# First norm with feature halves added on VectorE, and attention keys on the other row half of TensorE's array

### Which function is being tuned?

```python
h = tok(x)                              # patches @ W_lin, class token, positions
h = h + attn0(layernorm(h))             # W_up, conv, silu, state scan over 37 steps, W_down
h = h + ffn0(layernorm(h))              # 8 experts (top 2) and a shared one
h = h + attn1(layernorm(h))             # the attention below
h = h + ffn1(layernorm(h))              # 8 experts, top 1

def layernorm(x):                       # over the 256 features
    m = mean(x); v = var(x)
    return (x - m) / sqrt(v + 1e-5)

def attn1(x):                           # 16 heads of 16, causal
    c_q, c_kv = x @ W_dq, x @ W_dkv     # 64 features each
    Q, K, V = c_q @ W_uq, c_kv @ W_uk, c_kv @ W_uv
    return softmax(mask(Q @ K.T / 4)) @ V @ W_o
```

### What does the change do?

In the first stage VectorE adds the two halves of the embedded tile (`dve_sum`) and of the squares (`dve_fold`), and TensorE's mean and variance each become one product instead of two. In the attention ScalarE copies the key and value half of the compressed tile to partitions 0 to 63 (`ck`), the key weights move to those partitions too, and the keys' products read both there; the queries' and values' products stay where they were.

```diff
+        ck = carve(CH)
...
-        HALVED = {"attn": 0, "moe1": NCH}
+        HALVED = {"scan": 0, "attn": NCH, "moe1": 2 * NCH}
...
         def dve_sum(dve, s, c, ready, n):
 
-            h = hF
+            h = hF0 if s == "scan" else hF
...
                 if on(1):
-                    pe.wait_ge(embedded, k * 2 + 4)
                     pe_mean(pe, ln, k - 1, 4)
...
             def keys(c):
                 pe.wait_ge(q_copied, c + 1)
+                pe.wait_ge(ckv_rep, c * 2 + 2)
                 for m in range(2):
-                    mm = nc.tensor.matmul(ps[:, 6 + m, 0:CH], w_u[64:128, m * P:(m + 1) * P],
-                                          cc[64:128, :], start=True, stop=True)
+                    mm = nc.tensor.matmul(ps[:, 6 + m, 0:CH], w_u[0:64, D + m * P:D + (m + 1) * P],
+                                          ck[0:64, :], start=True, stop=True)
...
-                pe.wait_ge(ckv_rep, c + 1)
+                pe.wait_ge(ckv_rep, c * 2 + 1)
...
-                                          w_u[64:128, D:2 * D], start=True, stop=True)
+                                          w_u[64:128, 0:D], start=True, stop=True)
...
                                      ACT.Copy).then_inc(ckv_rep, 1)
+                nc.scalar.activation(ck[0:64, :], cc[64:128, :], ACT.Copy).then_inc(ckv_rep, 1)
...
             def dve_embed(k, j, on):
                 if on(1):
                     dve_center(dve, ln, k - 1, 4)
+                    dve_fold(dve, ln, k - 1, 1 - j)
                 if on(0):
                     dve.wait_ge(embedded_ps, k + 1)
...
+                    dve_sum(dve, ln, k, embedded, k * 2 + 6)
                 if on(1):
                     dve_scale(dve, ln, k - 1, 1 - j)
...
-        "w_u": np.concatenate([np.concatenate([g["L1_attn_W_uq"], zero], axis=1),
-                               np.concatenate([g["L1_attn_W_uk"], g["L1_attn_W_uv"]], axis=1)]),
+        "w_u": np.concatenate([np.concatenate([g["L1_attn_W_uq"], g["L1_attn_W_uk"]], axis=1),
+                               np.concatenate([g["L1_attn_W_uv"], g["L1_attn_W_uv"]], axis=1)]),
```

More of the change, by code:

```diff
@@ L2515 @@
         assert pieces[n].shape == (P, w), (n, pieces[n].shape)
-    zero = np.zeros((64, D), np.float32)
     dense = {
```

### What did one profiled run look like?

How to read it: one execution, slowest core, us unless ns; L and a number is a source line. 1 busy time by engine, 2 the same in 40 slices (tenths; PEclk the granted TensorE clock), 3 DMA queues, 4 the chain that set the end, 5 groups by cost and what they waited for, 6 DMA issues and landing times.

```text
span 1038.0 us, 17750 instructions
## 1 busy us (share of the span) xinstructions
PE 901.6 (87%) x6073; PEld 605.3 (58%) x6073; DVE 680.6 (66%) x1174; ACT 501.9 (48%) x946; POOL 288.1 (28%) x357
## 2 busy tenths in 40 slices
PE   7997677778778886799899999989999999759996
PEld 5773443333333332446677777747766666449896
DVE  1543688899999989664455454437777778555553
ACT  1224767888999885234222222234444444334342
POOL 4932512323433422000000000034444442242222
PEclk9997869999999988899999999978999999779999
DMA  6274478764212213840321111000000000163331
GB/s 251 82 251 161 177 224 254 195 151 126 59 42 55 58 33 109 371 182 41 106 86 48 47 47 47 0 0 2 2 2 1 0 1 2 62 208 93 87 101 42
DMA packets 96407, 98.67 MB, mean 95 GB/s; under 512 B 64462, under 2 KB 81743, under 8 KB 94800
## 3 DMA queue, kind: packets, MB, share of 16 engines
q1 hardware_dynamic: 93600, 90.44, 27.9%
q0 software_dynamic: 2736, 7.30, 1.9%
HBM read 71.04 MB, written 39.18 MB: 106 GB/s over the span
## 4 chain that ended last, share of the span: by engine, by line
PE 60%; DVE 16%; issue 11%; ACT 6%; DMA 4%; SPq 2%; ACTq 0%; DVEq 0%; POOL 0%; POOLq 0%
PE ps L556 9%; PE ps L618 9%; DVE mem L2080 5%; PE ps L1114 4%; PE ps L1558 4%; PE ps L1569 4%; PE ps L1444 3%; PE ps L1378 3%; PE ps L1233 2%; DVE mem L2064 2%; PE ps L1390 2%; PE ps L1141 2%; SPq L898 2%; PE ps L1400 1%; ACT mem L1679 1%
## 5 line engine op out<-in xcount | busy, mean ns | idle before, releaser
L1070 POOL TENSOR_TENSOR mem<-mem 128x296 f32<-128x296 f32 x128 | 86.8, 712 | 355.8 <-ACT mem L1774 315.4
L1679 ACT ACTIVATE mem<-ps 128x512 f32<-128x512 f32 x288 | 155.3, 617 | 24.1 <-PE ps L1193 17.0
L1047 POOL TENSOR_SCALAR mem<-mem,sm 128x16 f32<-128x16 f32 x148 | 99.7, 696 | 182.2 <-PE ps L1233 182.2
L1193 PEld LDWEIGHTS ps<-mem 64*128 64x128 bf16 x1140 | 62.2, 99 | 85.1 <-ACT mem L1679 67.1
L556 PE MATMUL ps<-mem 128*128 (+1 forms) x384 | 110.4, 417 | 0.6 <-DVE mem L529 0.6
L1200 PE MATMUL ps<-mem 64*128 64x512 bf16 x296 | 66.1, 412 | 49.3 <-DVE ps L2069 22.2
L618 PE MATMUL ps<-mem 128*128 128x296 f32 x352 | 100.9, 416 | 2.8 <-DVE mem L682 2.8
L642 ACT ACTIVATE mem<-ps 128x296 f32<-128x296 f32 x88 | 36.7, 417 | 137.1 <-PE ps L556 137.1
L1193 PE MATMUL ps<-mem 64*128 64x128 bf16 x1140 | 92.4, 229 | 7.0 <-ACT mem L1679 5.9
L2064 DVE TENSOR_TENSOR mem<-mem 128x1024 f32<-128x1024 f32 x72 | 88.1, 1223 | 14.8 <-ACT mem L1679 14.8
L2069 DVE TENSOR_TENSOR ps<-mem 128x1024 f32<-128x1024 f32 x72 | 88.6, 1231 | 6.5 <-ACT mem L1704 6.3
(11 more groups left out here) (259 smaller groups left out, 1606.2 us busy)
## 6 DMA issues: line engine op xcount, KB each, us to landing
mem<-gates SPq DMA_DIRECT2D x7, 1184.0 KB, 6.1
mem<-in_w SPq DMA_DIRECT2D x2, 4096.0 KB, 16.3
slots<-mem SPq DMA_DIRECT2D x1, 6682.0 KB, 24.2
mem<-slots SPq DMA_DIRECT2D x26, 257.0 KB, 2.7
mem<-in_patches SPq DMA_DIRECT2D x7, 864.0 KB, 4.6
mem<-factor_rows SPq DMA_DIRECT2D x296, 16.0 KB, 1.9
mem<-factor_rows SPq DMA_DIRECT2D x37, 128.0 KB, 2.4
mem<-delta_rows SPq DMA_DIRECT2D x9, 512.0 KB, 4.6
```

What stands on the lines that cost most here:

```text
L1047: nc.gpsimd.tensor_scalar(c_win4[:, t % WINS * 2 + r, :, w0:w0 + 8].rearrange("p j (x i) -> p j x i", i=2)[:, :, :, i], c_all[:, r * 16:r ...
L1070: last = nc.gpsimd.tensor_tensor(kbd[p % 2][:, a, im, :, :], bc(kT[cj][:, a, t0:t0 + L], 1, 8), bc(mask, 2, L), ALU.mult)
L1193: mm = nc.tensor.matmul(ps[:, ring_bank(at_), e * BT:(e + 1) * BT], a_stat[64 * r:64 * r + 64, g, e, :], delta_in[b % 2][64 * r:64 * r + 6 ...
L1679: nc.scalar.activation(decay_slots[b % 2][:, :, 4 * k:4 * k + 4], ps[:, ring_bank(at_), :].rearrange("p (e t) -> p t e", e=4), ACT.Exp).th ...
```

### How fast was the old version?

| | |
|---|---|
| median of 3 runs | 1031.52 us (1030.71 to 1038.61) |
| profiled execution | 1039.85 us, span 1038.0 us |
| TensorE, VectorE busy | 87%, 66% of the span |
| ScalarE, GpSimd busy | 48%, 28% |
| chain that ended last | TensorE 60%, VectorE 16%, issue 11%, ScalarE 6%, DMA 4% |
| 8.6 to 78 us (embedding) | TensorE 69.36 us busy of 69.40, VectorE 29.76, ScalarE 17.35, GpSimd 43.85; granted clock 1.00 |
| 684.5 to 880 us (attention) | TensorE 187.80 us busy of 195.50, VectorE 142.33, ScalarE 84.77, GpSimd 86.81; granted clock 0.96 |

### What did the forecast say?

The prediction took TensorE to bound the embedding almost alone and to be nearly always busy in the attention. From 1031.5 us it took 6 us (embedding) and 3 us (attention), giving 1022.5 us, range 1017.5 to 1028.

### What happened to the run time?

Faster: a run takes 0.73% less time than it did.

| | before | after |
|---|---|---|
| median of 20 runs each | 1036.65 us (1026.70 to 1042.29) | 1028.33 us (1017.28 to 1031.16) |
| ratio, 95% interval | | 0.9927 (0.9900 to 0.9954) |
| profiled execution | 1039.85 us, span 1038.0 us | 1023.47 us, span 1021.7 us |

The change makes the kernel 0.7% faster (0.46 to 1.00%). A ratio with its interval is estimated from the runs and is not quite the quotient of two medians. One of the twelve runs with the keys alone counts as slow (over 1.5% above the fastest of them), and the ratio and the fit at the end leave it out. The two profiled executions lie 16.3 us apart, twice the 8.3 us between the medians, so they can't be compared by their spans alone; stages have to be compared, and the granted clock beside them.

What follows compares the result with a forecast made beforehand.

Steps and rivals of the forecast that it cites:

- one wait: Embedding, where GpSimd runs: the fold between square and variance makes TensorE wait about 1 us.
- the term the sum started from: Time of the whole kernel before the change, taken as 1031.5 us.
- The forecast of 6 us for this half: Embedding: halved mean and variance take away 7 x 1.0 = 7 us; counted as 6 us with the fold's wait.
- the fold cost what the shorter variance saved: Embedding, last tile: the added fold costs as much as the shorter variance saves.
- forecast 0.73: Attention: keys on the lower rows overlap values, 0.73 us less for each of seven tiles, 5 us.
- forecast to cost 0.35 us: Attention: ScalarE's copy delays the eviction of the turned probabilities by 0.35 us in six tiles, 2 us.
- The net of 3 us: Attention: 5 us from keys overlapping values, less 2 us for the copy on ScalarE.
- the same nine us: Whole kernel: the forecast gains of 6 us in the embedding and 3 us in the attention.
- the case that the overlap is eaten and half of the first norm's gain lost: Attention gains 0 instead of 3 us, embedding 3 instead of 6 us; ends at 1028 us.

Runs made afterwards that it cites:

- keys alone: Kernel before with only the keys moved to the lower rows and their ScalarE copy, first norm unchanged: median 1029.94 us, ratio 0.9934 (0.9903 to 0.9964).
- first norm alone: Kernel before with only the halves added on VectorE in the first norm, keys unchanged: median 1030.48 us of 12 runs, ratio 0.9933 (0.9904 to 0.9961).
- copy later: Whole change with the keys' copy moved from the compression to behind the exponential of step 0: median 1022.85 us of 4 runs, ratio 0.9851.
- copy alone: Kernel before with the copy added to the compression and nothing reading it: 1037.10 us in one run.

### Why was the prediction right in its mechanism and wrong in its time?

The prediction named 1031.5 - 6 - 3 = 1022.5 us with a range up to 1028; the median was 1028.33 us. The gain came about in the two stages and by the two means that were forecast, though one wait stood at another place; the step that failed is the term the sum started from, the time of the kernel before.

**Main cause of the measured gain.** TensorE has less to do in a stage that it bounds almost alone, the embedding: VectorE adds the two feature halves first, so mean and variance are one product each instead of two. In the trace each fell from 1.00 to 0.50 us and one tile's iteration from 9.81 to 8.81 us. With this part of the change alone the embedding stage took 84.7 us instead of 90.8, the attention stayed at 207.8 (207.9 before), and the kernel took 1030.48 us beside 1036.57 (ratio 0.9933, 0.9904 to 0.9961). The forecast of 6 us for this half holds. With the whole change the stage was 7.1 us shorter, and not all of that is the change: from the first mean to the last up projection at full clock 60.98 us became 55.14, which is 5.8 us. Another 0.6 us came from the patch products ahead of the first mean and 1.1 us from the very last up projection (at a granted clock of 0.68 instead of 0.50), where the change takes no work away, and 0.5 us was lost around the last variance. With the first norm alone that last stretch took 9.33 us beside 9.27, so there, as forecast, the fold cost what the shorter variance saved.

**Where VectorE would hold TensorE up.** The new addition ahead of the variance, the fold, had been forecast to make TensorE wait about 1 us in the stretch where GpSimd is busy, since two convolution steps on VectorE had taken 4.50 us there. The size was near, 0.61 us ahead of the last tile; the place was not that of the convolution (34 us) but the first tile, at the start of GpSimd's work, where only the patch products stand between mean and variance and the fold took 1.83 us instead of 0.47. That fold ran against a GpSimd operation of two tensors from 17.59 to 19.71 us:

```profile
17.59 2.12 POOL L998 TENSOR_TENSOR mem<-mem 128x1024 f32<-128x1024 f32 x1
```

The fold started at 18.20 and ended at 20.03, 0.32 us behind it. With the first norm alone it took 1.33 us and with the copy later 1.43 us, and it ended 0.32 and 0.33 us behind the same GpSimd operation; the wait was at most 0.2 us there, so its size depends on how the two happen to meet. By the Trainium skill, "SBUF — State Buffer", section "SBUF: two separate sides", a VectorE instruction with two SBUF inputs and a GpSimd operation that reads SBUF contend for a shared port pair: the one that starts first holds it for its whole instruction, and the other one blocks. The first tile's fold agrees, with its 1.83 us. A later one doesn't: at 45.47 us a fold took its plain 0.47 us in the middle of a GpSimd operation with one tensor and a scalar, from 44.27 to 47.11. The measurement decides: here only GpSimd's two-tensor operations held an addition up to their end; inside those with one tensor the same addition took 0.47 to 0.69 us in this trace.

**Keys beside values.** Keys and values both used rows 64 to 127 of the array and ran one after the other, 2.05 us up to the next product; with the keys on rows 0 to 63 it is 1.19 us. At full clock one attention tile went from 24.08 to 23.33 us when the new copy was kept out of the way, so the overlap is worth 0.75 us a tile (forecast 0.73). With the copy present in both kernels it is 24.40 - 23.67 = 0.73 us. The Trainium skill, "TensorEngine Tiling (Array Packing)", section "Tiling Modes", says that different tiles of the array can load weights and multiply in parallel; the trace agrees, the first value pass starting 0.02 us behind the first key pass.

**The copy's price.** The keys' rows need a copy on ScalarE, and it was forecast to cost 0.35 us in each of six tiles, since the eviction queued behind it is what TensorE waits for. It measured 0.33 us a tile: 24.40 instead of 24.08 with the copy alone, and 23.67 instead of 23.33 with it in the whole change. Moved behind the exponential of the next step it showed no cost: the wait ahead of the output product fell from 0.61 to 0.20 us, and the kernel took 1022.85 us (ratio to before 0.9851, 0.9799 to 0.9904). The net of 3 us holds: the attention went from 207.9 to 204.5 us, and at full clock one tile from 24.08 to 23.67, 0.41 us for each of seven.

**The step that failed: the starting level.** The sum took the median of three runs, 1031.5 us, as the time before. Over 20 runs the same kernel took 1026.70 to 1042.29 us with a median of 1036.65, so the term was 5.1 us too small: two of the three runs lay among the seven lowest of the twenty, a matter of luck. From 1036.65 the same nine us lead to 1027.65, which is 0.7 us from the measured 1028.33. The range, from 1017.5 to 1028, held the doubt about the change but hardly any about the level, although three runs had already spread over 7.9 us. Its upper end came from the case that the overlap is eaten and half of the first norm's gain lost; 1031.5 - 3 is 1028.5 there and not 1028. That case didn't come about: both halves gave what was forecast, and the time lies where it does because the start was higher.

**What the level moves with.** The mean granted clock of TensorE. In 20 runs of the kernel after, time and clock go together with a correlation of -0.84, from 1017.28 us at 0.941 to 1031.16 at 0.922. One line with a common slope and a level for each kernel, fitted to 70 runs, gives 6.3 us for each 0.01 of clock, and these levels at 0.93 (the differences have standard errors of 0.5 to 0.6 us, the last one 0.9):

| | us at granted clock 0.93 | against before |
|---|---|---|
| before (23 runs) | 1038.1 | |
| first norm alone (12) | 1031.0 | -7.0 |
| keys alone (11) | 1033.7 | -4.4 |
| whole change (20) | 1027.5 | -10.6 |
| copy later (4) | 1025.0 | -13.0 |

So at one clock the halves add up within these errors (7.0 + 4.4 = 11.4 against 10.6), they lie near the stages (6.1 us of embedding and 4.3 of attention in the halves' own profiles), and the first norm is the larger one. The plain medians don't show this: the halves alone gave ratios of 0.9933 and 0.9934, the whole 0.9927, and the keys alone saved twice the 3.4 us expected of them. The whole change's runs had a mean clock of 0.9296, the runs of before 0.9327, the keys alone 0.9364. Taking some 10 us of full-clock work out of 1038 us lowers the mean by only about 0.0007 itself, an estimate from these numbers. The 20 runs of the whole change were also taken apart from the 50 others. Whether the rest of the clock's difference comes from the change or from the moment of the runs stays open.

### What carries over to other kernels?

In a stage that one engine bounds almost alone, work moved to an engine with room is worth its full time on the bound one (1.0 us less in each iteration here), less what the new chain costs where the pipeline is still filling. Products over 64 rows that follow each other gained here from standing on opposite row halves of the array (0.75 us a tile); the copy that this needs belongs where no eviction that TensorE waits for queues behind it, which was worth 0.33 us a tile. And before an absolute time is forecast, its level wants more than three runs: forecast the difference, and give the range the spread of the level.

### What did the runs show of the hardware that was not expected?

- VectorE's addition of two tensors was held to the end of a GpSimd operation of two tensors: 1.83, 1.33 and 1.43 us instead of 0.47 in three runs, each ending 0.32 to 0.33 us behind it.
- The same kernel's time on one core spreads over 1.5% (1026.70 to 1042.29 us), and the granted clock goes with it. In the experts of the first layer, with the same 978 products and GpSimd idle, the stretch took 257.3 us at a granted clock of 0.97 and 252.3 us at 0.99. The levels of the clock are 1.2 and 2.4 GHz, so some ten microseconds more at the lower one are enough for these five (an estimate: half of the work of that time is lost).
- An activation's own time overstates what it costs in a queue. The copy lasts 0.45 us in the timeline, but the next activation starts 0.35 us behind it (782.32 to 782.67), and the tile became 0.32 us longer when the copy was added alone.
